# Scratch of query and key parts in the order feature, head, token: stack loads in 8 KB runs, projection stores split in three

## The diff under test

The scratch's feature and head dimensions change places: [.., head x feature, token] becomes [.., feature, head, token]. For a stack load, the 8 heads of a feature now lie in one run of 8 x 512 bfloat16, 8 KB; both sides of the DMA are written as 16 rows of 4096 elements. For the stores, the three parts go in three DMAs of 128 rows of 1 KB, whose DRAM side is (8 heads) x (16 features) x 512. The waits for stored batches count 13 DMAs instead of 5.

```diff
@@ phase_project, sync
                     for j, (s, m) in enumerate(QK4):
                         for made in (s_hi, s_mid, s_lo):
                             sp.wait_ge(made[par], it * 4 + j + 1)
-                        sp.dma_start(k.split[ds(b, 1), s, :, m * P:(m + 1) * P, :].rearrange("b c p t -> p (b c) t"),
-                                     parts[par][:, s, m, :, :]).then_inc(s_st[par], 16)
+                        for c in range(3):
+                            sp.dma_start(k.split[ds(b, 1), s, c, :, m * (H // 2):(m + 1) * (H // 2), :].rearrange("b e h t -> (b h) e t"),
+                                         parts[par][:, s, m, c, :]).then_inc(s_st[par], 16)
                 for par in ALLX:
-                    sp.wait_ge(s_st[par], B // 2 * 80)
+                    sp.wait_ge(s_st[par], B // 2 * 208)
@@ phase_project, scalar (two places) and vector (one place)
-                    act.wait_ge(s_st[par], it * 80)
+                    act.wait_ge(s_st[par], it * 208)
@@ phase_core
         def stack_loads(eng, b, par, half, reps, s, dst):
             for r, part in reps:
-                src = k.split[ds(b, 1), s, part, half * P:(half + 1) * P, :].rearrange("b (h e) t -> e (b h) t", e=HD)
-                eng.dma_start(dst[par][r * HD:(r + 1) * HD, half * 8:half * 8 + 8, :], src).then_inc(s_ld[half][par], 16)
+                src = k.split[ds(b, 1), s, part, :, half * 8:half * 8 + 8, :].rearrange("b e h t -> (b e) (h t)")
+                eng.dma_start(dst[par][r * HD:(r + 1) * HD, half * 8:half * 8 + 8, :].rearrange("e h t -> e (h t)"), src).then_inc(s_ld[half][par], 16)
@@ build
-        k.split = scratch("qk_split", [B, 2, 3, D, N], BF16)
+        k.split = scratch("qk_split", [B, 2, 3, HD, H, N], BF16)
```

More of the change, by code:

```diff
@@ L595, in _ @@
                     if not own:
-                        dve.wait_ge(s_st[par], it * 80)
+                        dve.wait_ge(s_st[par], it * 208)
                         for i in range(TB):
```

## The program it belongs to

```python
x = x + L0_attn(layernorm(x), ...)            # causal, silu on q, k, v, norms clipped, scales per head
x = x + L0_xattn(layernorm(x), ctx, ctx, mask, ...)
x = x + L0_ffn(layernorm(x), ...)             # 8 experts, top 1
x = x + L1_attn(layernorm(x), ...)            # a scan and a feed-forward
x = x + L1_xattn(layernorm(x), ctx, ctx, ...)
x = x + L1_ffn(layernorm(x), ...)

# each attention, H = 16 heads, HD = 16 features:
Q = (x_q @ W_Q + b_Q).reshape(B, L, H, dk).transpose(0, 2, 1, 3)
K = (x_k @ W_K + b_K).reshape(B, S, H, dk).transpose(0, 2, 1, 3)
V = (x_v @ W_V + b_V).reshape(B, S, H, dk).transpose(0, 2, 1, 3)
scores = jnp.einsum('bhld,bhsd->bhls', Q, K) / jnp.sqrt(jnp.float32(dk))
attn = jax.nn.softmax(scores, axis=-1)
out = jnp.einsum('bhls,bhsd->bhld', attn, V).transpose(0, 2, 1, 3).reshape(B, L, H * dk) @ W_O + b_O
```

## Baseline

| | |
|---|---|
| median of 3 runs | 2889.23 us (2885.35 to 2898.44) |
| the profiled execution | 2899.46 us, span 2897.6 us |
| TensorE busy (matmul) | 2402.7 us, 83% |
| VectorE busy | 1648.7 us, 57% |
| ScalarE busy | 1292.5 us, 45% |
| granted TensorE clock, mean | 0.903 |
| DMA | 269.93 MB in 246465 packets, mean 93 GB/s |
| queue 1 (issued from SyncE) | 212576 packets, 227.52 MB, 36.6% of 16 engines |
| queue 10 (issued from ScalarE) | 30656 packets, 32.12 MB, 4.5% of 16 engines |

### One profiled run, no edit

The page is one execution under the profiler, slowest core; times in us unless marked ns, Lnnn a source line. Parts: engine busy times, 40 slices in busy tenths (PEclk is TensorE's granted clock), DMA queues, the critical chain, the costliest instruction groups (busy, mean ns, idle before and its releaser), DMA issues. The chain is left out here.

```text
span 2897.6 us, 42922 instructions
## 1 busy us (share of the span) xinstructions
PE 2402.7 (83%) x12166; PEld 1204.6 (42%) x12215; DVE 1648.7 (57%) x4481; ACT 1292.5 (45%) x1996; POOL 641.2 (22%) x509
## 2 busy tenths in 40 slices
PE   7938989979289999997539999389978589999965
PEld 3413444456123333334516666256655322222233
DVE  5756767535377776752602222346636478878657
ACT  4714655626236665563103333123315437767721
POOL 4530111004411121102230000454433400000022
PEclk9968999989679999998769999699999779999976
DMA  3476766256935455503831110200005865565121
GB/s 126 162 144 84 117 111 93 49 176 227 186 64 86 74 83 80 100 11 108 272 122 33 33 34 32 77 26 0 0 1 187 213 99 79 99 88 84 36 69 64
DMA packets 246465, 269.93 MB, mean 93 GB/s; under 512 B 19104, under 2 KB 217248, under 8 KB 246176
## 3 DMA queue, kind: packets, MB, share of 16 engines
q1 hardware_dynamic: 212576, 227.52, 36.6%
q10 hardware_dynamic: 30656, 32.12, 4.5%
q0 software_dynamic: 3072, 8.39, 0.9%
HBM read 168.35 MB, written 98.44 MB: 92 GB/s over the span
## 5 line engine op out<-in xcount | busy, mean ns | idle before, releaser
L909 ACT ACTIVATE core_probs<-core_t 128x1024 f32<-128x1024 f32 (+3 forms) x768 | 680.6, 912 | 427.4 <-PE core_t L832 184.9
L785 PE MATMUL core_s<-core_ks,core_qs 96*128 96x512 bf16 (+3 forms) x1536 | 530.1, 382 | 183.3 <-DMA core_ks<-qk_split 88.0
L829 PE MATMUL core_t<-core_qs,core_ks 99*128 99x512 bf16 (+3 forms) x1536 | 479.3, 359 | 13.8 <-ACT core_probs L909 7.4
L986 DVE CUSTOM_DVE_ANT_0 core_scratch<-core_s,core_add_q 128x512 f32<-128x512 f32 x512 | 342.4, 689 | 168.7 <-PE core_s L785 135.1
L785 PEld LDWEIGHTS core_s<-core_ks,core_qs 96*128 96x128 bf16 x1536 | 128.0, 98 | 673.5 <-DVE core_rowmax L989 225.9
L989 DVE TENSOR_REDUCE core_rowmax<-core_s 128x1 f32<-128x512 f32 x512 | 335.2, 687 | 84.8 <-PE core_s L785 77.9
L816 PE MATMUL core_o<-core_probs,core_vs 128*32 128x512 f32 (+3 forms) x3072 | 370.8, 555 | 0.7 <-ACT core_probs L909 0.7
L986 DVE CUSTOM_DVE_ANT_0 core_scratch<-core_s,core_ahead_q 128x128 f32<-128x128 f32 (+3 forms) x512 | 234.9, 488 | 115.3 <-PE core_s L785 106.7
L747 POOL TENSOR_TENSOR core_negrest<-core_negmax,core_negpart 8x512 f32<-8x512 f32 x48 | 55.2, 1149 | 1046.8 <-ACT core_negpart L926 1046.8
L829 PEld LDWEIGHTS core_t<-core_qs,core_ks 99*128 99x128 bf16 x1536 | 149.8, 99 | 146.3 <-ACT core_probs L909 40.4
L832 PE MATMUL core_t<-core_one_k,core_neg_ident 128*128 128x512 bf16 x464 | 178.6, 385 | 0.0
(11 more groups left out here) (233 smaller groups left out, 3368.2 us busy)
## 6 DMA issues: line engine op xcount, KB each, us to landing
qk_split<-proj_parts SPq DMA_DIRECT2D x96, 384.0 KB, 2.7
core_qs<-qk_split SPq DMA_DIRECT2D x288, 128.0 KB, 4.8
core_ks<-qk_split SPq DMA_DIRECT2D x252, 128.0 KB, 7.5
v_heads<-proj_v SPq DMA_DIRECT2D x24, 1024.0 KB, 5.0
core_vs<-v_heads SPq DMA_DIRECT2D x24, 1024.0 KB, 10.8
attn_out<-core_attn SPq DMA_DIRECT2D x24, 512.0 KB, 3.3
proj_cx<-in_ctx ACTq DMA_DIRECT2D x16, 512.0 KB, 4.4
expert_w<-in_moe_w SPq DMA_DIRECT2D x8, 1024.0 KB, 7.7
```

Of the source, the lines that this page charges most:

```text
L785: nc.tensor.matmul(s_bank[u % 2][:, 0:n], qs[par][0:SROWS, h, i * P:(i + 1) * P], ks[par][0:SROWS, h, 0:n], start=True, stop=True).then_in ...
L829: last = nc.tensor.matmul(out, ks[par][0:MROWS, h, kt * P:(kt + 1) * P], qs[par][0:MROWS, h, c0:N], start=True, stop=not masked)
L909: nc.scalar.activation(probs[s % 2][:, 2 * pair:2 * pair + 2, c0:N], t_bank[pair][:, :, c0:N], ACT.Exp, scale=scale).then_inc(s_exp[pair], 1)
L986: nc.vector.tensor_tensor_reduce(out=scratch[u % 2][:, 0:n], in0=s_bank[u % 2][:, 0:n], in1=add, scale=1.0, scalar=-3.0e38, op0=ALU.add, o ...
```

## A guess before measuring

The prediction took writes into few partitions to bound the loads at core starts, and 8 engines the projections' store tails. 12 us lost less 5 us gained made 7 us slower, 2896 us, range 2863 to 2915.

## On the chip

Change in run time: +1.3%.

The changed kernel takes 2929.14 us (median of 4 runs, 2927.86 to 2930.14) against 2889.07 us before: ratio 1.0133, 95% interval 1.0109 to 1.0158, so 1.3% slower.

A forecast was written before the change was run, and what follows sets the result against it.

The forecast's parts named there:

- stores would lose half of the engines: Projection's stores: dealt along the outermost 8 heads, so 8 engines instead of 16, at most half of 390 GB/s.
- earlier stores have slack: Projection's stores before the last four: double-buffered tiles give them slack, so only the tail in front of each core costs.
- 4 us step: Projection's last four stores, 1.57 MB: 8.1 us instead of 4.15, about 4 us more before each core, 12 in all.
- the loads are not bound by packet size: First stack loads of each core: 117 GB/s against 381 to 404 for 1 KB stores; writes into 16 partitions are the limit.
- a tenth of the first loads' time, 5 us, would still come back: Start of each of three cores: 8 KB runs save about 10% of 16.4 us, three times, 5 us.
- The sum: Whole kernel: 12 us lost in store tails less 5 us gained in first loads, 7 us slower, 2896 us.

## Afterwards

### Why the prediction had the direction right and the size wrong

**What decided.** The kernel became 1.3% slower, 2929.14 us against 2889.07, because the new stores are written with 8 heads as the outermost dimension of their DRAM side, so that 8 DMA engines carry them instead of 16, and the projection makes data faster than they drain. With the store loop unrolled in both, walking 16 features outermost instead of 8 heads took the kernel from 2931.74 to 2906.13 us, 25.6 us, with the same bytes, 1 KB rows and number of DMAs (the rows then land in other places of the scratch, which mixes heads and features). And the old order of the scratch with stores of 8 outermost, at unchanged loads, was as slow (ratio 1.0123) as the whole change (1.0133), so neither the order of the rows in DRAM nor the loads made the loss. Two readings of the traces say that it is 8 engines. When only these stores run, the 16 engines are on average 0.52 busy and move 169 GB/s (2313.5 to 2322 us), and 0.51 and 173 GB/s still after SyncE has issued the last store (2320.1 to 2322), which speaks against SyncE as what keeps them idle; before, the same stage moved 344 GB/s, twice as much, at a share of 1.04. And a store with 8 outermost leaves 8 packets of under 512 B where one with 16 or 128 outermost leaves 16.

**A second bound lies just behind.** Each DMA instruction of the new stores takes SyncE 0.62 us, or 0.55 with 16 outermost, against 0.33 for 128 rows one behind the other, and twelve are needed in a batch. With 16 outermost this is the larger part of what is left: unrolling SyncE's store loop, which makes the batch in each DMA a constant instead of a register, then took 13.5 us off (2919.67 to 2906.13, in two groups of runs whose kernel before took 2895.3 us in both). With 8 outermost unrolling gave nothing (ratio 1.0128 against 1.0133): twelve such stores took 8.2 us early in the first projection and 12.1 at the end of the last, unrolled. The split in three alone, with cheap patterns, cost 0.1% (ratio 1.0010, interval 1.0000 to 1.0020).

**The step that stores would lose half of the engines** was right, and a single experiment could have hidden it: with 16 outermost and the loop not unrolled only a part came back (ratio 1.0083), and 13.5 us more only when the issue was made cheaper. The prediction's figure, 8 engines at half of 390 GB/s, was the author's assumption: no row of the trace before shows it, and no run shows 195 GB/s as the mean rate of these stores. The runs showed in its place 169 GB/s at a share of 0.52, and 8 small packets a store.

**The step that failed: earlier stores have slack, as the tiles are double buffered, so only the last batch's stores cost, 4 us a phase and 12 us in all.** Measured were about 33 us. Slack of tiles only shifts work; it must also drain at the rate at which it is made. A batch of the last projection moves 1.57 MB of parts and 1.05 MB of values besides the context it reads. At 195 GB/s, half of the rate that the prediction took for 16 engines, the parts alone take 8.1 us, the values at full rate 2.7 us and the context's 0.52 MB 1.3 us, together 12.1 us, an estimate from the rates of the trace before. At the 169 GB/s that the stores moved alone after the change, the parts take 9.3 us and the sum is 13.3, an estimate too. Before, the last projection's batches of stores began 12.0, 10.4 and 6.6 us after one another, since the last batches have less other work beside them; after, the last three gaps were 12.2, 12.0 and 11.8 us. So the 8 engines are just about full, or a little more, in the loop, and cannot follow at its end. What doesn't drain piles up: from the last part made on GpSimd to the first load of the last core passed 4.4 us before and 17.1 us after, 12.7 us more where 4 had been put. Of that 4 us step itself only the rate was a little off: 9.3 us at 169 GB/s instead of 8.1 at 195. The 390 GB/s were taken from slices of 381 to 404 in a stretch that moves the values' 2 KB rows and the context too; the stores alone had moved 344 before the change. Over the three starts TensorE's wait grew from 88.0 to 121.2 us; the first grew by 5.0 (27.0 to 32.0), where a batch of the projection has 17 us, the last by 13.7 (31.0 to 44.7). As the first loads took as long as before, the 33.2 us are the tails.

**The step that the loads are not bound by packet size** was right; **that a tenth of the first loads' time, 5 us, would still come back** was wrong. With runs of 8 KB instead of 1 KB, the first loads of the last core moved 117 GB/s as before and took 16.8 us instead of 16.4. The cause is shown in part only. The same bytes put into 48, 32 and 16 partitions by one DMA each, instead of 16 by every one, took 12.8 us at 160 GB/s, and the kernel got from ratio 1.0133 to 1.0072. That experiment halves the number of load DMAs as well, so the part of each is not told apart; the direction is that of few partitions as the limit. That the loads read DRAM where the faster stores write it was not tested apart. Why few partitions should be slow, no run here shows.

**The sum**, 12 - 5 = 7 us slower and 2896 us, up to 2915 at most, had fewer engines as the cause and the sign right, and missed the backlog: its tail was about a third of the one measured, and its gain wasn't there. The forecast did not lean on the sign either: it gave 0.43 to a time within 0.5% and 0.35 to a slower one.

### What to carry to other kernels

Read the outermost dimension of a DMA's DRAM side before looking at its run length: 8 there instead of 128 halved the rate here (169 against 344 GB/s when the stores were alone, at a share of 0.52 against 1.04), and three dimensions where two would do nearly doubled its time on SyncE (0.33 to 0.62 us). When a transfer is slow, compare it with another of the same packet size; here 1 KB stores ran at nearly three times the rate of 1 KB loads (344 against 117 GB/s), and runs of 8 KB won nothing. For a stream behind a double buffer, compare the time to drain a batch with the time to make one: if draining is slower by 1 us, the tail pays for every batch, not only for the last.

### What the runs showed of the hardware that was not expected

- The number of small packets (under 512 B) on the profile's page went with the outermost dimension of the stores' DRAM side: 16 for each store with 16 or 128 rows outermost, 8 for each with 8 outermost, at the same 128 rows of 1 KB.
- The DMA instruction on SyncE for 128 rows of 1 KB took 332 ns as one list of rows, 547 ns as 16 x 8 x 512 and 624 ns as 8 x 16 x 512 (medians of 288).
- The same transfer into 16 partitions moved 117 GB/s in 16 runs of 8 KB and in 128 runs of 1 KB. With 8 KB runs the steady core's engines were hardly less busy, 0.53 against 0.57, at 91 GB/s.
- The time of a DMA instruction on SyncE was not fixed: with the loop unrolled, twelve identical stores with 8 outermost grew from 8.2 us to 12.1 us; with 16 outermost they kept to 7.7 to 8.0 us up to the last batch, which took 9.6.
